# Spreading the first image's gates without the transpose, and the second group's transposes ahead of the other spreads

## The chip, the cores and the metric

One core of one Trainium2 chip runs the whole kernel. The metric is the time of one execution in device microseconds (us); lower is better. Five engines work side by side, each through its own queue in program order, and meet only at semaphores: PE (TensorE, matmuls and transposes), DVE (VectorE), ACT (ScalarE), POOL (GpSimd) and SP (SyncE, which issues DMAs).

## The reference

The input is eight images of 32 channels and 16 x 16 points. Three layers follow one another: attention over all points of an image with a residual and a group norm; attention in windows of 16 tokens with four heads; and a feed-forward layer of eight experts, of which each token uses its two best. The change lies in the last one:

```python
router_probs = softmax(x @ router_w + router_b)          # x: layer-normed tokens (8, 256, 32)
top_p, top_i = top_k(router_probs, 2)
top_p = top_p / sum(top_p)
expert_out = einsum('bnd,edc->bnec', x, expert_w) + expert_b
gathered = take_along_axis(expert_out, top_i[..., None], axis=2)
t = t + einsum('bnk,bnkc->bnc', top_p, gathered)
```

The kernel does not gather. For each token it makes eight gates, one for each expert, of which six are zero, multiplies the token's 32 channels by each gate, and multiplies the 256 gated values by all expert weights.

## The kernel before

Eight images are two groups (g = 0, 1) of four images (b = 0 to 3). Four images of 32 channels fill the 128 partitions, and the 256 tokens of an image lie in the free dimension as two halves of 128. Everything is in float32. All code is written by hand for each engine; the order of the calls at the end of an engine's block is the order of its queue, and nothing reorders it. An engine whose next instruction waits for a semaphore does nothing else meanwhile.

A matmul call in float32 leaves two records in the trace, a transpose call one.

The expert layer, for one group, runs through these steps:

- `copy` on PE copies the centred tokens of each image to all 128 partitions, four times over (the rows are 4 experts x 32 channels); `copied_tokens` on ACT takes them out of PSUM into `copied`.
- DVE makes the gates in some twenty short steps, both groups interleaved; `share_scaled` (L1016) is the last and signals `gate_ready`. In `gate` tokens are partitions, and the columns are half, image and expert.
- `turn_gates` on PE (L483) transposes the gates, so that (image, expert) become partitions and tokens columns; `turned_gates` on ACT (L711) takes them out of PSUM into `gate_t` and signals `gate_t_ready`.
- `spread_gates` on PE (L506) multiplies a constant matrix of zeros and ones by `gate_t`, which repeats each gate over the 32 partitions of its expert. Each image and each chunk k of four experts is one matmul call on 32 rows of the array; the four images use four different row groups. The table `SPREAD_AT` says which PSUM bank takes which image.
- Images 0 to 2: `apply_gate` on DVE (L1022) reads the spread gates out of PSUM, multiplies them by `copied` and writes `gated`. Image 3: `spread_gates3` on ACT (L715) copies the spread gates into `spread3`, and `apply_gate3` on POOL (L275) multiplies.
- `experts` on PE (L533) sums over all 256 gated rows; `expert_bias` (L522) adds the biases by `gate_t`; `finish` on DVE (L1032) adds the residual, and SP stores the result, a DMA for each group.

The tail of the queues before, in their order:

```python
# PE
copy(0, 1); copy(1, 1); turn_gates(0); spread_gates(0); turn_gates(1)
expert_bias(0); spread_gates(1); expert_bias(1); experts(0); experts(1)
# ACT
copied_tokens(0, 1); turned_gates(0); copied_tokens(1, 1)
spread_gates3(0); turned_gates(1); spread_gates3(1)
# DVE
share_scaled(1); apply_gate(0, 0), (0, 1), (0, 2), (1, 0), (1, 1), (1, 2); finish(0); finish(1)
```

Of the kernel before, what the change touches and what calls it, by code (L numbers as in the profile page):

```python
# [18 lines left out]
P = 128  # L19
B, C, HH, WW = 8, 32, 16, 16  # L20
T = HH * WW
GB = P // C
GROUPS = B // GB
HALVES = T // P
# [17 lines left out]
CHUNKS = EXPERTS * C // P  # L42
# [35 lines left out]
def build(nc, x, packs, out):  # L78
# [3 lines left out]
    with ExitStack() as ctx:  # L82
# [6 lines left out]
        def sem(name):  # L89
            return ctx.enter_context(nc.semaphore(name))  # L90
# [4 lines left out]
        def const(part, name):  # L95
            a, b = columns(part, name)
            return packed[part][:, a:b]
# [5 lines left out]
        ident, ones, gather4, center, mean32, head_of_k, own_window, allowed, member4, rank = (  # L103
            const("second", n) for n in LAYOUT["second"])
# [56 lines left out]
        def routes(name, inner=EXPERTS):  # L161
            return per_group(name, [P, TOK, inner] if inner > 1 else [P, TOK])
# [9 lines left out]
        gate = routes("gate", C)  # L172
# [8 lines left out]
        bank = [ctx.enter_context(nc.psum_tensor(f"bank_{g}", [P, 4, 512], F32)) for g in range(GROUPS)]  # L181
# [4 lines left out]
        loaded = {part: sem(f"{part}_loaded") for part in LAYOUT}  # L186
# [19 lines left out]
        logit_done, top2_ready, exp2_ready, gate_ready, gate_t_done, gate_t_ready = (  # L206
            sem(n) for n in ("logit_done", "top2_ready", "exp2_ready", "gate_ready", "gate_t_done",
                             "gate_t_ready"))
# [5 lines left out]
        spread3_done, spread3_ready, gated3_ready = (sem(n) for n in ("spread3_done", "spread3_ready", "gated3_ready"))  # L214
# [17 lines left out]
        CENTER_BANK, LN_VAR_BANK = [0, 3], 1  # L232
        Q1_BANK, K1_BANK, SCORE1_BANK, PV1_BANK = 2, 3, 2, 2
        LOGIT_BANK, GATE_T_BANK, EXPERT_BANK = 2, 2, 0
        SPREAD_AT = [[(0, 1), (0, 2), (0, 3), (1, 1)], [(1, 2), (1, 3), (0, 1), (1, 1)]]
        COPY_BANK = [1, 3]

        block = ctx.enter_context(nc.Block())
# [57 lines left out]
        def _(pe):  # L296
            mm = nc.tensor.matmul
# [185 lines left out]
            def turn_gates(g):  # L483
                pe.wait_ge(gate_ready, g + 1)
                for half in range(HALVES):
                    last = nc.tensor.transpose(bank[g][:, GATE_T_BANK, half * P:(half + 1) * P],
                                               gate[g][:, half * GB:(half + 1) * GB, :], ident)
                last.then_inc(gate_t_done, 1)
# [11 lines left out]
            def spread_gate(g, b, k):  # L500
                rows = slice(b * C, (b + 1) * C)
                at_g, at = SPREAD_AT[g][b]
                return mm(bank[at_g][:, at, k * T:(k + 1) * T], spread[rows, k, :], gate_t[g][rows, :],  # L503
                          start=True, stop=True)

            def spread_gates(g):  # L506

                pe.wait_ge(gate_t_ready, g + 1)
                pe.wait_ge(copied_ready[g], 2)
                if g == 0:  # L510
                    pe.wait_ge(copied_ready[1], 1)
                    pe.wait_ge(loaded["fifth"], 16)
                else:
                    pe.wait_ge(spread3_ready, 1)
                    pe.wait_ge(gated_ready[0], CHUNKS)
                for k in range(CHUNKS):
                    for b in (3, 0, 1, 2):
                        spread_b = spread_gate(g, b, k)
                        if k == CHUNKS - 1:
                            spread_b.then_inc(spread3_done if b == 3 else spread_done[g], 1)  # L520

            def expert_bias(g):  # L522

                mm(bank[g][:, EXPERT_BANK, 0:T], expert_b, gate_t[g][:], start=False, stop=False)
# [71 lines left out]
            copy(0, 1)  # L596
            copy(1, 1)
            turn_gates(0)
            spread_gates(0)
            turn_gates(1)  # L600
            expert_bias(0)
            spread_gates(1)
            expert_bias(1)
            experts(0)
            experts(1)
# [2 lines left out]
        def _(act):  # L608
# [106 lines left out]
            def spread_gates3(g):  # L715
                act.wait_ge(spread3_done, g + 1)
                at_g, at = SPREAD_AT[g][3]
                act.activation(spread3[g][:], bank[at_g][:, at, :], ACT.Copy).then_inc(spread3_ready, 1)  # L718
# [52 lines left out]
        def _(dve):  # L771
# [250 lines left out]
            def apply_gate(g, b):  # L1022
                dve.wait_ge(copied_ready[g], b // 2 + 1)
                dve.wait_ge(spread_done[g], b + 1)
                shape = [P, CHUNKS, T]
                at_g, at = SPREAD_AT[g][b]
                v.tensor_tensor(gated[g][:, b * CHUNKS:(b + 1) * CHUNKS, :],  # L1027
# [208 lines left out]
```

## Time and profile before

| | |
|---|---|
| time, median of 3 runs | 59.69 us (59.22 to 61.15) |
| the profiled execution | 59.74 us |
| its span, first to last instruction | 57.8 us |
| mean granted TensorE clock | 0.996 of full speed |
| PE busy | 47.1 us (81%) |
| DVE busy | 38.4 us (66%) |
| ACT busy | 30.1 us (52%) |
| POOL busy | 9.1 us (16%) |

The profiled execution's time is 1.9 us more than its span, and stands 0.05 us above the median. The stage that the change touches begins at 47.7 us of the span, when the first group's gates are ready. Busy shares are averages over stages with different limits; in this last stage no engine is busy throughout, and what counts is which wait ends last.

### The profile page before, as it was taken

How to read it: one execution, taken by the hardware profiler on the slowest of the kernel's cores; microseconds unless marked ns; L12 is line 12 of the kernel's file. 1: busy time of each engine (PE TensorE's matmuls, PEld its weight loads, DVE VectorE, ACT ScalarE, POOL GpSimd, SP SyncE). 2: the span in 40 equal slices, each digit the busy share in tenths (PEclk: the TensorE clock that was granted, in tenths of full speed). 3: DMA queues.
4: the chain of work that ended last, by engine and by line, in shares of the span. 5: the costliest groups of instructions: out<-in, count | busy, mean ns of one | idle time of the engine just before them, and what ended most of it. 6: DMA issues, size and time to landing. Idle time of an engine off the chain costs nothing.

```text
span 57.8 us, 1530 instructions
## 1 busy us (share of the span) xinstructions
PE 47.1 (81%) x613; PEld 34.3 (59%) x613; DVE 38.4 (66%) x108; ACT 30.1 (52%) x86; POOL 9.1 (16%) x18
## 2 busy tenths in 40 slices
PE   2989993897898988985766999879999986989610
PEld 1647862694656566525465998558898844463300
DVE  0000649999999497406957999993368997489530
ACT  0803028999796208285794099286751856513000
POOL 3029993002001000000000000000000000086200
PEclk9999999999999999999999999999999999999998
DMA  0653993000000000000000000000000000000022
GB/s 0 153 168 58 378 388 152 0 0 0 0 11 0 0 0 0 0 0 0 0 6 0 17 0 11 0 0 11 0 0 0 0 0 0 0 0 0 0 91 91
DMA packets 1446, 2.22 MB, mean 38 GB/s; under 512 B 160, under 2 KB 1056, under 8 KB 1440
## 3 DMA queue, kind: packets, MB, share of 16 engines
q1 hardware_dynamic: 1152, 1.93, 9.8%
q10 hardware_dynamic: 288, 0.20, 1.1%
q8 instruction: 4, 0.07, 0.5%
q14 instruction: 2, 0.02, 0.1%
HBM read 1.87 MB, written 0.26 MB: 37 GB/s over the span
## 4 chain that ended last, share of the span: by engine, by line
PE 38%; DVE 28%; ACT 18%; DMA 5%; issue 5%; DVEq 0%; ACTq 0%
ACT prob L625 8%; DMA pack_first<-in_pack_first 5%; ACT q L684 5%; PE bank L503 4%; PE bank L360 4%; PE bank L315 3%; PE bank L349 3%; PE bank L465 3%; DVE gated L1027 2%; PE bank L316 2%; DVE prob L911 2%; DVE shifted L898 2%; PE bank L448 2%; PE bank L404 2%; DVE sum L903 2%
## 5 line engine op out<-in xcount | busy, mean ns | idle before, releaser
L279 POOL TENSOR_TENSOR gated<-spread,copied 128x512 f32<-128x512 f32 x2 | 2.6, 1278 | 33.7 <-ACT spread L718 33.7
L625 ACT ACTIVATE prob<-bank,neg_max 128x256 f32<-128x256 f32 x16 | 7.4, 476 | 0.5 <-DVE neg_max L801 0.3
L801 DVE TENSOR_REDUCE neg_max<-bank 128x2 f32<-128x512 f32 x8 | 5.4, 683 | 0.8 <-PE bank L336 0.7
L792 DVE TENSOR_SCALAR q<-bank,pack_first 128x256 f32<-128x256 f32 x2 | 1.0, 484 | 6.4 <-PE bank L316 6.4
L349 PE MATMUL bank<-pack_second,prob 128*128 128x128 f32 x32 | 4.6, 281 | 0.5 <-ACT prob L625 0.5
L1027 DVE TENSOR_TENSOR gated<-bank,copied 128x512 f32<-128x512 f32 x6 | 3.8, 684 | 1.3 <-PE bank L503 1.3
L349 PEld LDWEIGHTS bank<-pack_second,prob 128*128 128x128 f32 x32 | 3.4, 140 | 1.8 <-ACT prob L625 1.0
L806 DVE COPY prob_t<-bank 128x512 f32<-128x512 f32 x6 | 3.9, 667 | 0.0
L434 PE MATMUL bank<-pack_third,ln_out 128*32 128x128 f32 x128 | 3.7, 273 | 0.0
L496 PE MATMUL bank<-centered,pack_fourth 128*128 128x256 f32 x16 | 3.6, 379 | 0.0
L684 ACT ACTIVATE q<-bank 32x256 f32<-32x256 f32 x8 | 3.0, 374 | 1.2 <-PE bank L426 1.0
L620 ACT ACTIVATE k<-bank,pack_first 128x256 f32<-128x256 f32 x2 | 0.9, 473 | 4.9 <-PE bank L315 4.9
L434 PEld LDWEIGHTS bank<-pack_third,ln_out 128*32 128x32 f32 x128 | 3.4, 110 | 0.1
L690 ACT ACTIVATE v<-bank 128x512 f32<-128x512 f32 x4 | 2.3, 588 | 2.3 <-PE bank L434 2.3
L303 PE MATMUL bank<-warm 128*128 128x256 bf16 x11 | 2.5, 415 | 1.1 <-POOL warm L255 1.1
L448 PE MATMUL bank<-k,q 128*64 128x64 f32 x64 | 2.3, 225 | 1.3 <-ACT q L684 1.3
L625 ACT ACTIVATION_READ_ACCUMULATOR prob<-bank,neg_max 128x1 f32 x16 | 3.3, 207 | 0.0
L496 PEld LDWEIGHTS bank<-centered,pack_fourth 128*128 128x128 f32 x16 | 3.0, 190 | 0.4
L336 PE MATMUL bank<-k,q 32*128 32x256 f32 x32 | 2.3, 399 | 1.2 <-DVE v L797 1.2
L722 ACT ACTIVATE copied<-bank 128x512 f32<-128x512 f32 x4 | 2.4, 591 | 1.5 <-PE bank L496 1.5
L448 PEld LDWEIGHTS bank<-k,q 128*64 128x64 f32 x64 | 2.0, 138 | 1.8 <-ACT q L684 1.8
L503 PE MATMUL bank<-gate_t,pack_fifth 32*128 32x256 f32 x32 | 2.3, 399 | 0.7 <-ACT gate_t L713 0.7
(120 smaller groups left out, 104.9 us busy)
## 6 DMA issues: line engine op xcount, KB each, us to landing
pack_third<-in_pack_third SPq DMA_DIRECT2D x1, 624.0 KB, 4.0
pack_second<-in_pack_second SPq DMA_DIRECT2D x1, 337.0 KB, 2.8
pack_fourth<-in_pack_fourth SPq DMA_DIRECT2D x1, 288.0 KB, 4.2
x_in<-in_x SPq DMA_DIRECT2D x2, 128.0 KB, 2.9
out_tokens<-result SPq DMA_DIRECT2D x2, 128.0 KB, 1.7
pack_first<-in_pack_first ACTq DMA_DIRECT2D x1, 132.0 KB, 3.0
pack_fifth<-in_pack_fifth SPq DMA_DIRECT2D x1, 128.0 KB, 3.9
pack_values<-in_pack_values ACTq DMA_DIRECT2D x1, 64.0 KB, 3.1
```

Of the source, the lines that this page charges most:

```text
L279: pool.tensor_tensor(gated[g][:, 3 * CHUNKS:, :], spread3[g][:], copied[g][:, 3, :].unsqueeze(1).broadcast_to([P, CHUNKS, T]), ALU.mult)\
L303: mm(bank[0][:, FILL_BANK, 0:T], warm[:, 0:P], warm[:], start=True, stop=True)
L349: last = nc.tensor.transpose(bank[g][:, b, col:col + P], prob0[g][:, half, b, to * P:(to + 1) * P], ident)
L434: last = mm(bank[g][h * PAIR:(h + 1) * PAIR, n, (p % 4) * P:(p % 4 + 1) * P], tokens, wv1[:, h * P:(h + 1) * P], start=True, stop=True)
L448: last = mm(scores[side * half:(side + 1) * half, q, :, s, :], q1[g][:, w, :, :], k1[g][:, w, :, :], start=True, stop=True)
L496: last = mm(bank[g][:, COPY_BANK[n], j * T:(j + 1) * T], copies[:, 2 * n + j, :], centered[g][:], start=True, stop=True)
L503: return mm(bank[at_g][:, at, k * T:(k + 1) * T], spread[rows, k, :], gate_t[g][rows, :], start=True, stop=True)
L625: act.activation(prob0[g][:, half, b, :], bank[g][:, b, half * T:(half + 1) * T], ACT.Exp, bias=neg_max0[g][:, half, b:b + 1], accum_out=s ...
L684: act.activation(q1[g][rows, :, b, :], bank[g][rows, Q1_BANK, 0:T].rearrange("p (w t) -> p w t", w=WINDOWS), ACT.Copy, scale=float(HD) ** ...
L801: v.tensor_reduce(neg_max0[g][:, :, b], bank[g][:, b, :].rearrange("p (h t) -> p h t", h=HALVES), AX, ALU.max, negate=True).then_inc(max0_ ...
L806: v.tensor_copy(prob0_t[g][:, b, :, :], bank[g][:, b, :]).then_inc(turned0_dve[g], 1)
L1027: v.tensor_tensor(gated[g][:, b * CHUNKS:(b + 1) * CHUNKS, :], bank[at_g][:, at, :].rearrange("p (k t) -> p k t", k=CHUNKS), copied[g][:, ...
```

## The change

The first image of the first group no longer goes through the transpose. A new function, `spread_first_image`, takes each gate column of that image (128 tokens in the partitions) as the stationary operand, repeated 32 times, and the identity matrix as the moving one: the product has 32 equal rows, which are that gate for 128 tokens. That is two halves x two chunks x four experts = 16 matmul calls, each on all 128 rows and 32 columns of the array, in place of 2 of the former kind. It waits for `gate_ready` and one copy of the tokens, not for `gate_t`.

On PE the second group's `turn_gates` moves ahead of the first group's other spreads; these are now images 3, 1 and 2. In the second group images 3, 0 and 1 are spread first, and image 2 by itself afterwards, because images 2 and 3 change banks in `SPREAD_AT` and only image 2's bank waits for ACT's `spread_gates3(0)`. ACT, DVE, POOL and SP keep their order.

```diff
-        SPREAD_AT = [[(0, 1), (0, 2), (0, 3), (1, 1)], [(1, 2), (1, 3), (0, 1), (1, 1)]]
+        SPREAD_AT = [[(0, 1), (0, 2), (0, 3), (1, 1)], [(1, 2), (1, 3), (1, 1), (0, 1)]]
...
-            def spread_gates(g):
-
-                pe.wait_ge(gate_t_ready, g + 1)
-                pe.wait_ge(copied_ready[g], 2)
-                if g == 0:
-                    pe.wait_ge(copied_ready[1], 1)
-                    pe.wait_ge(loaded["fifth"], 16)
-                else:
-                    pe.wait_ge(spread3_ready, 1)
-                    pe.wait_ge(gated_ready[0], CHUNKS)
+            def spread_first_image():
+
+                pe.wait_ge(gate_ready, 1)
+                pe.wait_ge(copied_ready[0], 1)
+                at_g, at = SPREAD_AT[0][0]
+                for half in range(HALVES):
+                    for k in range(CHUNKS):
+                        for e in range(GB):
+                            own = gate[0][:, half * GB, k * GB + e:k * GB + e + 1].broadcast_to([P, C])
+                            last = mm(bank[at_g][e * C:(e + 1) * C, at, k * T + half * P:k * T + (half + 1) * P],
+                                      own, ident, start=True, stop=True)
+                last.then_inc(spread_done[0], 1)
+
+            def spread_images(g, images):
+
                 for k in range(CHUNKS):
-                    for b in (3, 0, 1, 2):
+                    for b in images:
                         spread_b = spread_gate(g, b, k)
                         if k == CHUNKS - 1:
                             spread_b.then_inc(spread3_done if b == 3 else spread_done[g], 1)
+
+            def spread_gates0():
+
+                pe.wait_ge(gate_t_ready, 1)
+                pe.wait_ge(copied_ready[0], 2)
+                pe.wait_ge(copied_ready[1], 1)
+                pe.wait_ge(loaded["fifth"], 16)
+                spread_images(0, (3, 1, 2))
+
+            def spread_gates1():
+
+                pe.wait_ge(gate_t_ready, 2)
+                pe.wait_ge(copied_ready[1], 2)
+                pe.wait_ge(gated_ready[0], CHUNKS)
+                spread_images(1, (3, 0, 1))
+                pe.wait_ge(spread3_ready, 1)
+                spread_images(1, (2,))
...
             turn_gates(0)
-            spread_gates(0)
+            spread_first_image()
             turn_gates(1)
+            spread_gates0()
             expert_bias(0)
-            spread_gates(1)
+            spread_gates1()
             expert_bias(1)
```

PE's queue from the first group's transposes to the second group's biases, before. L486 is `turn_gates`, L503 the spreads, L524 `expert_bias`; a bank's number is that of its group of banks, and `gate_t_0` is the first group's.

```order
L486 MATMUL bank_0<-pack_second,gate_0 128x128
L503 MATMUL bank_1<-gate_t_0,pack_fifth 128x256 [waits copied_ready_1,fifth_loaded,copied_ready_0,gate_t_ready]
L503 MATMUL bank_0<-gate_t_0,pack_fifth 128x256 x3
L503 MATMUL bank_1<-gate_t_0,pack_fifth 128x256
L503 MATMUL bank_0<-gate_t_0,pack_fifth 128x256 x3
L486 MATMUL bank_1<-pack_second,gate_1 128x128 [waits gate_ready]
L486 MATMUL bank_1<-pack_second,gate_1 128x128
L524 MATMUL bank_0<-gate_t_0,pack_third 128x256
L503 MATMUL bank_1<-gate_t_1,pack_fifth 128x256 [waits spread3_ready,gated_ready_0,copied_ready_1,gate_t_ready]
```

The same stretch of PE's queue with the change. L515 is `spread_first_image`, and `expert_bias` has become L546.

```order
L486 MATMUL bank_0<-pack_second,gate_0 128x128
L515 MATMUL bank_0<-pack_second,gate_0 32x128 [waits copied_ready_0,gate_ready]
L515 MATMUL bank_0<-pack_second,gate_0 32x128 x15
L486 MATMUL bank_1<-pack_second,gate_1 128x128 [waits gate_ready]
L486 MATMUL bank_1<-pack_second,gate_1 128x128
L503 MATMUL bank_1<-gate_t_0,pack_fifth 128x256 [waits copied_ready_1,fifth_loaded,copied_ready_0,gate_t_ready]
L503 MATMUL bank_0<-gate_t_0,pack_fifth 128x256 x2
L503 MATMUL bank_1<-gate_t_0,pack_fifth 128x256
L503 MATMUL bank_0<-gate_t_0,pack_fifth 128x256 x2
L546 MATMUL bank_0<-gate_t_0,pack_third 128x256
L503 MATMUL bank_0<-gate_t_1,pack_fifth 128x256 [waits gated_ready_0,copied_ready_1,gate_t_ready]
```

The 16 new products and the second group's two transposes now stand ahead of the spreads that read `gate_t_0`, where these came right behind the first group's transposes.

ACT's queue in the same stretch, with the change (before it is the same, with other line numbers). L736 is `turned_gates`, L745 `copied_tokens`, L741 `spread_gates3`.

```order
L745 ACTIVATE copied_0<-bank_0 128x512 [waits copy_done_0]
L736 ACTIVATE gate_t_0<-bank_0 128x256 [waits gate_t_done]
L745 ACTIVATE copied_1<-bank_1 128x512 [waits copy_done_1]
L741 ACTIVATE spread3_0<-bank_1 128x512 [waits spread3_done]
L736 ACTIVATE gate_t_1<-bank_1 128x256 [waits gate_t_done]
L741 ACTIVATE spread3_1<-bank_0 128x512 [waits spread3_done]
```

Nothing moved here: the copy of the second group's transposed gates still stands behind the first group's `spread_gates3`.

## Rows read from the trace of the kernel before

**Rows 1.** Chain of waits that ended last, from 48 us: start us, us, what.

```profile
48.20 0.39 ACT gate_t L713
...
48.64 1.14 PE bank L503 x13
...
49.80 0.60 ACT spread L718
50.40 0.28 ACT gate_t L713
...
50.78 1.24 PE bank L503 x16
...
52.06 0.09 DVE gated L1027
...
54.09 1.10 PE bank L528 x16
...
55.22 0.48 DVE result L1034
```

**Rows 2.** Who waited for whom, 47.5 to 56 us: total, times, longest.

```profile
ACT spread L718 <- PE bank L503: 2.0, 2, 1.2
DVE gated L1027 <- PE bank L503: 1.3, 2, 1.1
```

**Rows 3.** Timeline of ACT, 48 to 53 us: start, us, what, [idle before <-releaser].

```profile
48.20 0.38 ACT L713 ACTIVATE gate_t<-bank 128x256 f32<-128x256 f32 x1 [0.81 <-PE bank L486]
...
49.80 0.60 ACT L718 ACTIVATE spread<-bank 128x512 f32<-128x512 f32 x1 [0.73 <-PE bank L503]
50.29 0.38 ACT L713 ACTIVATE gate_t<-bank 128x256 f32<-128x256 f32 x1
51.91 0.60 ACT L718 ACTIVATE spread<-bank 128x512 f32<-128x512 f32 x1 [1.24 <-PE bank L503]
```

**Rows 4.** Timeline of DVE, 48 to 56 us.

```profile
48.66 0.23 DVE L1019 TENSOR_TENSOR gate<-gate,token_rstd 128x64 f32<-128x64 f32 x1
49.94 1.89 DVE L1027 TENSOR_TENSOR gated<-bank,copied 128x512 f32<-128x512 f32 x3 [1.05 <-PE bank L503]
52.06 1.89 DVE L1027 TENSOR_TENSOR gated<-bank,copied 128x512 f32<-128x512 f32 x3 [0.23 <-PE bank L503]
53.86 0.47 DVE L1034 SCALAR_TENSOR_TENSOR result<-bank,pack_first,tok 128x256 f32<-128x256 f32 x1
```

**Rows 5.** Timeline of PE, 47.5 to 55.6 us.

```profile
47.73 0.44 PE L486 MATMUL bank<-pack_second,gate 128*128 128x128 f32 x2 [0.29 <-DVE gate L1019]
48.64 1.15 PE L503 MATMUL bank<-gate_t,pack_fifth 32*128 32x256 f32 x16 [0.47 <-ACT gate_t L713]
49.71 0.44 PE L486 MATMUL bank<-pack_second,gate 128*128 128x128 f32 x2
49.99 0.60 PE L524 MATMUL bank<-gate_t,pack_third 128*128 128x256 f32 x2
50.78 1.15 PE L503 MATMUL bank<-gate_t,pack_fifth 32*128 32x256 f32 x16 [0.20 <-ACT gate_t L713]
51.86 0.70 PE L524 MATMUL bank<-gate_t,pack_third 128*128 128x256 f32 x2
52.48 1.07 PE L528 MATMUL bank<-gated,pack_fourth 128*32 128x256 f32 x16
```

**Rows 6.** Line 434, the window layer's values: ns min/median/max, first and last start.

```profile
L434 PEld LDWEIGHTS bank<-pack_third,ln_out x128: 106/110/110, 32.1 to 35.4; 128*32 128x32 f32 x128
L434 PE MATMUL bank<-pack_third,ln_out x128: 272/273/297, 32.1 to 35.5; 128*32 128x128 f32 x128
```

**Rows 7.** Timeline of PE, 35.50 to 35.76 us, where two shapes meet.

```profile
35.31 0.51 PE L434 MATMUL bank<-pack_third,ln_out 128*32 128x128 f32 x12
35.75 0.48 PE L398 MATMUL bank<-tok,pack_second 128*128 128x256 f32 x1
```

**Rows 8.** Timeline of POOL, 48 to 56 us, the second group.

```profile
52.59 1.28 POOL L279 TENSOR_TENSOR gated<-spread,copied 128x512 f32<-128x512 f32 x1 [0.83 <-ACT spread L718]
```

## The prediction, made before the changed kernel ran

> **What bounds the kernel now.** I read the page first, for the share of each engine and the chain that ended last, then the last ten microseconds of that chain in order of time, then the timelines of ACT, DVE and PE over the same stretch, and last the forms of matmul elsewhere in the program that resemble the new ones.
>
> The chain is to be read from its end. The result waits for PE's expert matmuls (54.09), these for DVE's gating, and DVE's second group for PE's spread of that group (50.78 to 52.02). That spread waits for ACT's copy of the transposed gates, and here lies the point of the case: the chain passes through ACT's `spread` at 49.80 before it comes to ACT's `gate_t` at 50.40 [rows 1]. The second group's gates were ready on DVE at 48.66 + 0.23 = 48.89 [rows 4], but their copy stood in ACT's queue behind the copy of image 3 of the first group, and that copy waited for PE's first spread, which ended at 48.64 + 1.15 = 49.79 [rows 3, 5]. So the end of the kernel hangs on the start of the first group's spread (48.64), by this path: PE spread, ACT `spread`, ACT `gate_t` (0.49 after the start of `spread`), PE spread of the second group, DVE.
>
> DVE, too, waits for the first spread: it sits idle for 1.05 until 49.94, and then only 0.23 between its two groups [rows 2, 4]. The three gatings of a group are (1.89 - 0.69) / 2 = 0.60 apart, with 0.69 for a single one (that is the usual mean of the line, 684 ns on the page; 1.89 holds three of them overlapped). A look at DVE alone would say that its six gatings in a row are the bound and that an earlier first one moves all of them. The gap of 0.23 says otherwise: DVE has caught up with its supply before the second group begins, so the second group's start is set by PE, not by the first gating.
>
> **What the change takes and adds, part by part.** The sum is made against the profiled execution (59.74, of which 57.8 is span); the median of the runs is 0.05 lower.
>
> *The new products.* 16 calls are 32 records, on 128 rows and 32 columns, with 128 columns streamed. The nearest row has just this form: line 434, 128 records, four column tiles side by side, 31 steps of four from 32.1 to 35.5, which is 0.11 for four records [rows 6]. 32 records are 8 steps: 8 x 0.11 = 0.88. The one thing that no row shows is the stationary operand: one gate column read 32 times, where line 434 reads 32 neighbours. Its cost lies between the pace of four side by side (0.88 in all) and one record after another, a weight load of 110 ns each [rows 6], 32 x 0.11 = 3.52. I take 0.88, since the form of tile and stream is that of line 434 and the load moves the same count of values.
>
> *The changes of form.* PE now goes from 128 x 128 tiles to 128 x 32, back, and then to 32 x 128. What such a change costs is seen where line 434 ends: 12 records, three steps from 35.31, should give the engine free at 35.31 + 3 x 0.11 = 35.64, and the next form began at 35.75: 0.11 [rows 7]. At least it is nothing, if the engine hides it behind the wait; at most it is somewhat more than 0.11. I take 0.11 each time.
>
> *The path on PE, step by step.* The first group's two transposes begin at 47.73 as before. A pair of transposes holds PE for 0.28 (49.71 to 49.99 [rows 5]). Then a change of form: the products begin at 47.73 + 0.28 + 0.11 = 48.12 and are issued by 49.00. Another change: the second group's transposes begin at 49.11. Their gates are ready at 48.89 [rows 4], so PE does not wait for them; were the products faster, it would. Then 0.28 and a third change: the first group's other spreads begin at 49.50. Before, they began at 48.64, as soon as ACT's `gate_t` was there [rows 1, 5]. They now stand 0.86 later, behind work that they don't need.
>
> *The spreads themselves.* Three images in place of four save nothing: the four run on different rows of the array, 16 records in 1.15 [rows 5], which is four steps, and three images need four steps too. So the spread ends 0.86 later.
>
> *What hangs on them.* ACT's `spread` moves from 49.80 to 50.66 and, 0.49 later, `gate_t` of the second group from 50.29 to 51.15, for ACT's order is unchanged: that PE has the transposes done earlier (49.11 + 0.44 = 49.55, against 49.71 + 0.44 = 50.15) is of no use, since ACT is stuck in its wait for image 3. The second group's spread moves from 50.78 to 51.64, DVE's second group from 52.06 to 52.92, the expert matmuls from 54.09 to 54.95 and everything behind them by as much. POOL's second product, 52.59 + 1.28 = 53.87 [rows 8], moves to 54.73 and stays just ahead of DVE's end, 53.95 + 0.86 = 54.81.
>
> *The gain.* The first gating needs only the new products. The last of them starts at about 48.89 and takes 0.27 [rows 6], so it ends at 49.16; DVE starts 0.15 after PE's end (49.79 to 49.94), at 49.31 instead of 49.94, and DVE's gates are finished by then. This gain of 0.63 ends at once: the second gating needs the other spreads, which end at 49.50 + 1.15 = 50.65, so it starts at 50.80, where before it started at 49.94 + 0.60 = 50.54. DVE's group ends at 50.80 + 0.60 + 0.69 = 52.09, and waits 0.83 for 52.92 in place of 0.23.
>
> *The second image 2 by itself.* Its four records come after those of the three others and can share only the last step with them, so PE holds the rows for three steps more; a step is a quarter of 50.78 to 51.86 less the change of form, (1.08 - 0.11) / 4 = 0.24: +0.65 to +0.97 for three or four steps with a step of 0.22 to 0.24. DVE needs image 2 only 1.20 after image 0, so this is covered there. On PE it pushes the biases and the first group's experts: 52.48 + 0.86 + 0.72 = 54.06, and these hold PE for 1.07 less the overlap of the last step (0.38) plus one step, 0.91, until 54.97. DVE's data for the second group's experts come at 54.95. The cover is thus just used up; I count 0, and up to 0.3 for the range.
>
> The sum: 59.74 + 0.86 = 60.60 for an execution like the profiled one, 60.55 for one like the median.
>
> A rule of the Trainium skill speaks for more ("TensorE: Matmul & The Clock Gate", Part 3, The mechanism): a weight load overlaps with a running matmul only where the row groups differ. The new products all use all four row groups, so by it each load would stand alone, and the products would take about the 3.52 above. The trace does not bear this out for line 434, where 128 loads of 110 ns (14 in sum) went by in 3.4 beside the matmuls [rows 6]; no row shows it for a repeated column.
>
> **The rivals.**
> 1. *The products do not run side by side* (slower). Speaks for it: the repeated column, which no row shows; against it: the form of line 434. At one record at a time they take 3.52 in place of 0.88, all of it on the path: 60.55 + 2.64 = 63.2. From 0.038 a record on, against 0.028, it is over 2% slower. This is also what the rule on weight loads would give.
> 2. *The change does what it says* (faster): the earlier first gating carries through, six gatings follow one another from 49.31, the last ends at 49.31 + 5 x 0.60 + 0.69 = 53.00 in place of 53.95, and the time is 58.75. It needs the second group's spread done by about 51.0; ACT's order stands against it, and with it the second spread can't even begin then. It would have to be that ACT's image 3 isn't waited for.
> 3. *The changes of form are hidden*: the products begin at 48.01 and are out by 48.89, the transposes start at 48.94, the spreads at 49.22, or at 49.12 if their first step fills faster behind running work than after an idle stretch (its four steps took 0.97 where 0.86 is the steady pace). The delay is 0.48 to 0.58: 60.2.
> 4. *PE's tail becomes the bound*: image 2 alone, the second biases and the first group's experts end after DVE: 60.6 to 60.9.
>
> **How the numbers follow.** The forecast with a delay between 0.7 and 1.0 has 0.55, rival 3 0.17, rival 4 0.15, rival 1 0.08 and rival 2 0.03; 0.02 is left for what I don't see. The range: from 60.2 (rival 3) less 0.3, as single runs of the kernel lie from 59.22 to 61.15, to 60.9 (rival 4) plus 0.3: 59.9 to 61.2. Over 2% slower means 60.9 or more: rival 1 and the top of rival 4 with the spread of the runs, 0.15. Over 2% faster means 58.5, which even rival 2 does not quite reach: 0.02. Within 2%, about what a measurement of this kernel can tell from no change: 0.83.
>
> **What would show it right or wrong.** In the profile after: 32 new records in about 0.9 to 1.1, from 48.1; ACT's `spread` of the first group at 50.66 (49.80 before) with a longer wait for PE ahead of it; DVE's first gating near 49.3, alone, then an idle stretch of some 0.8 until 50.8, and one of 0.8 ahead of the second group; the second group's expert matmuls at about 54.95. The prediction fails if ACT's `gate_t` of the second group comes earlier than 50.29 in spite of its place in the queue, or if the new products take 0.04 a record and more.

## The result and the profile after

The changed kernel took 60.7 us in the median of 4 runs (60.38 to 61.37), against 59.79 us of the kernel before; the ratio is 1.0245 with an interval of 1.018 to 1.031. So it is slower by more than the noise; whether by more than 2% is not settled, since the interval reaches across that line. The ratio, here and below, compares runs in the fast state alone; the two medians, over all runs, are 1.5% apart. The forecast was 60.55 us in a range of 59.9 to 61.2, which holds the time, but with 0.83 for "within 2%", and the ratio lies above that.

The profiled execution took 60.97 us with a span of 59.1 us, at a mean granted clock of 0.996 as before. This is the chain of waits that ended last in it; it answers to [rows 1].

```profile
48.16 0.44 PE bank L486 x2
48.60 1.01 PE bank L515 x32
49.62 0.37 PE bank L486 x2
49.98 1.07 PE bank L503 x10
...
51.08 0.60 ACT spread L741
51.67 0.28 ACT gate_t L736
...
52.00 1.28 PE bank L503 x16
```

Before, the chain entered PE's first spread through ACT's copy of the first group's transposed gates. Now it runs on PE without a break from the transposes (48.16) through the new products (L515) and the second group's transposes to the spread. Behind that it is the same as before, through ACT's copy of image 3 and only then its copy of the second group's gates.

The timeline of all engines in the same execution (start, us, what, idle before); it answers to [rows 3 to 5].

```profile
48.16 0.44 PE L486 MATMUL bank<-pack_second,gate 128*128 128x128 f32 x2 [0.28 <-DVE gate L1042]
...
48.53 1.08 PE L515 MATMUL bank<-pack_second,gate 128*32 128x128 f32 x32
...
49.55 0.44 PE L486 MATMUL bank<-pack_second,gate 128*128 128x128 f32 x2
49.78 0.69 DVE L1050 TENSOR_TENSOR gated<-bank,copied 128x512 f32<-128x512 f32 x1 [0.45 <-PE bank L515]
...
49.91 1.14 PE L503 MATMUL bank<-gate_t,pack_fifth 32*128 32x256 f32 x12
...
51.08 0.60 ACT L741 ACTIVATE spread<-bank 128x512 f32<-128x512 f32 x1 [1.56 <-PE bank L503]
51.22 1.29 DVE L1050 TENSOR_TENSOR gated<-bank,copied 128x512 f32<-128x512 f32 x2 [0.75 <-PE bank L503]
51.57 0.38 ACT L736 ACTIVATE gate_t<-bank 128x256 f32<-128x256 f32 x1
...
52.00 1.17 PE L503 MATMUL bank<-gate_t,pack_fifth 32*128 32x256 f32 x16 [0.32 <-ACT gate_t L736]
...
53.10 0.70 PE L546 MATMUL bank<-gate_t,pack_third 128*128 128x256 f32 x2
...
53.30 1.89 DVE L1050 TENSOR_TENSOR gated<-bank,copied 128x512 f32<-128x512 f32 x3 [0.80 <-PE bank L503]
...
56.47 0.48 DVE L1057 SCALAR_TENSOR_TENSOR result<-bank,pack_first,tok 128x256 f32<-128x256 f32 x1 [0.89 <-PE bank L550]
```

Since the two executions differ ahead of this stage, times here are best counted from the first group's transposes: 47.73 before, 48.16 now. On that clock the first gating starts 0.59 earlier (49.78 - 48.16 = 1.62, against 49.94 - 47.73 = 2.21). The other spreads start 0.84 later (1.75 against 0.91), ACT's `spread` follows at 2.92 against 2.07, DVE's second group at 5.14 against 4.33. From the transposes to the start of the last result the stage takes 56.47 - 48.16 = 8.31 us, against 55.22 - 47.73 = 7.49: 0.82 more. DVE now waits three times (0.45, 0.75 and 0.80), where it waited twice (1.05 and 0.23).

So 0.82 us of the difference between the two profiled executions, 60.97 - 59.74 = 1.23, lie in the stage of the change, and 0.43 in front of it, where both kernels do the same. Those 0.43 are complete by 8 us: the second group's first projections (line 315) start at 7.60 before and at 8.03 now, and from there to the first group's gate transposes it is 40.13 us in both. What the change costs and what only this execution cost is what the experiments had to part.

### The profile page after: what moved, and what is told of

Its sections match the earlier page's. It is cut to its first block, busy times and chain, and to the rows that moved or that the text cites. A ratio compares the mean times of both kernels' runs of the same rounds, so it can differ in the third digit from the quotient of the medians.

```text
span 59.1 us, 1586 instructions
## 1 busy us (share of the span) xinstructions
PE 48.7 (82%) x641; PEld 35.5 (60%) x641; DVE 38.5 (65%) x108; ACT 30.1 (51%) x86; POOL 9.1 (15%) x18
## 4 chain that ended last, share of the span: by engine, by line
PE 41%; DVE 27%; ACT 17%; DMA 5%; issue 5%; DVEq 0%; ACTq 0%
ACT prob L648 8%; DMA pack_first<-in_pack_first 5%; ACT q L707 4%; PE bank L503 4%; PE bank L360 4%; PE bank L315 3%; PE bank L349 3%; PE bank L465 2%; PE bank L336 2%; DVE gated L1050 2%; PE bank L316 2%; DVE prob L934 2%; DVE shifted L921 2%; PE bank L448 2%; PE bank L404 2%
## 5 line engine op out<-in xcount | busy, mean ns | idle before, releaser
L745 ACT ACTIVATE copied<-bank 128x512 f32<-128x512 f32 x4 | 2.4, 591 | 1.5 <-PE bank L496 1.5
L336 PEld LDWEIGHTS bank<-k,q 32*128 32x128 f32 x32 | 1.8, 225 | 1.6 <-issue 1.3
```

The source lines that it names most:

```text
L336: scored = mm(bank[g][:, b, half * T:(half + 1) * T], q0[g][rows, half * P:(half + 1) * P], k0[g][rows, :], start=True, stop=True)
```

## The experiments

The stage of each run is counted as above, and its change to before is set against the ratio that was timed.

| kernel | stage, us | other spreads start at | change of the stage / 59.7 us | ratio timed (95% interval) |
|---|---|---|---|---|
| before | 7.49 | 0.91 | | |
| changed kernel | 8.31 | 1.75 | +1.4% | 1.0245 (1.018 to 1.031) |
| changed kernel, again | 8.30 | 1.75 | +1.4% | 1.017 (1.008 to 1.026) |
| ACT's copies exchanged | 7.91 | 1.75 | +0.7% | 1.0057 (1.001 to 1.010) |
| and the first biases later | 7.68 | 1.74 | +0.3% | 0.9999 (0.995 to 1.005) |
| PE as before, ACT's copies exchanged | 7.32 | 0.91 | -0.3% | 0.9957 (0.988 to 1.003) |
| products alone | 7.93 | 1.38 | +0.7% | 1.008 (1.003 to 1.013) |
| transposes alone | 8.17 | 1.59 | +1.1% | 1.0073 (1.002 to 1.012) |
| image 2 with the rest | 8.30 | 1.74 | +1.4% | 1.0116 (1.005 to 1.018) |
| products twice | 9.17 | 2.61 | +2.8% | 1.024 (1.018 to 1.030) |

**The changed kernel again.** No edit.

> The changed kernel itself, in five rounds beside the kernel before on one chip. The stage is counted from the first group's gate transposes to the last result: 55.22 - 47.73 = 7.49 us before, 56.47 - 48.16 = 8.31 us after. Theory: only the queue order in this stage costs, 0.82 us, and what else stood between the two profiled executions (the stage began 0.43 us later) is the draw of one execution; then the ratio is 1.014 and the stage begins anywhere from 47.7 to 48.2. Rival: the change also costs ahead of its stage; then the stage begins near 48.16 again and the ratio is 1.020 to 1.025.

The timeline of PE and DVE, first transposes and last result:

```profile
48.42 0.44 PE L486 MATMUL bank<-pack_second,gate 128*128 128x128 f32 x2 [0.28 <-DVE gate L1042]
...
56.72 0.48 DVE L1057 SCALAR_TENSOR_TENSOR result<-bank,pack_first,tok 128x256 f32<-128x256 f32 x1 [0.88 <-PE bank L550]
```

The stage is 8.30 us again, the ratio 1.017 (1.008 to 1.026). The stage began at 48.42 here, outside the 47.7 to 48.2 of the theory and beyond the rival's 48.16. PE lost this time at 40 us, in a pause ahead of the last 31 of the 128 records of line 465, for which the profile names no wait (timeline of PE):

```profile
40.38 0.46 PE L465 MATMUL bank<-prob_t,v 128*32 128x32 f32 x31 [0.79 <-issue]
```

Neither the profile of before nor the first profile of the changed kernel has this pause, so this execution bears witness for the stage alone. In the profiled executions of the other experiments the stage began anywhere between 46.79 and 48.05, with the same code ahead of it. The rival, a cost in front of the stage, is not settled by this run: the ratio's interval holds the values of both.

**ACT's two copies exchanged.**

```diff
-            spread_gates3(0)
-            turned_gates(1)
+            turned_gates(1)
+            spread_gates3(0)
```

> The changed kernel with one exchange in ACT's queue: the second group's copy of the transposed gates ahead of the first group's spread of image 3. Theory (ACT's copy is held up behind image 3, whose spread PE does later): the copy runs some 1.2 us earlier, PE then reaches the second group's spread as soon as the first group's biases are through, 3.45 us after the stage's start in place of 3.84, and the stage takes 7.92 us, 0.39 less than the 8.31 of the changed kernel; ratio to before 1.007. Rival (the new products or the spread of image 2 by itself make PE's tail the bound): no change, 8.31 us and 1.014.

The timeline of PE, ACT and DVE:

```profile
47.34 0.44 PE L486 MATMUL bank<-pack_second,gate 128*128 128x128 f32 x2 [0.28 <-DVE gate L1042]
...
49.19 0.38 ACT L736 ACTIVATE gate_t<-bank 128x256 f32<-128x256 f32 x1 [0.51 <-PE bank L486]
50.16 0.70 PE L546 MATMUL bank<-gate_t,pack_third 128*128 128x256 f32 x2
...
50.78 1.24 PE L503 MATMUL bank<-gate_t,pack_fifth 32*128 32x256 f32 x16
...
55.25 0.48 DVE L1057 SCALAR_TENSOR_TENSOR result<-bank,pack_first,tok 128x256 f32<-128x256 f32 x1 [0.88 <-PE bank L550]
```

ACT now copies the second group's gates 1.85 us after the stage's start (3.41 in the changed kernel), and PE's second spread follows the biases (L546) at 3.44 with no wait named ahead of it. The stage is 7.91, 0.40 less, as expected: half of the loss went through ACT's queue. What is left is that PE itself is late.

**And the first group's biases behind the second spread.**

```diff
             spread_gates0()
-            expert_bias(0)
             spread_gates1()
+            expert_bias(0)
             expert_bias(1)
```

> As the run with ACT's two copies exchanged, and the first group's biases on PE moved behind the second group's spread. Theory: the second group's spread follows right behind the first's, 2.72 us after the stage's start, DVE's second group is then no longer starved and starts 4.26 us after it (4.33 before the change, 5.14 with it), and the stage takes 7.45 us if DVE sets the end, 7.7 us if PE's tail does (image 2, both biases and the first group's experts behind one another); ratio 0.999 to 1.004. Rival (products as such are what costs): 8.31 us.

The timeline of PE and DVE:

```profile
47.39 0.44 PE L486 MATMUL bank<-pack_second,gate 128*128 128x128 f32 x2 [0.28 <-DVE gate L1042]
...
49.13 2.94 PE L503 MATMUL bank<-gate_t,pack_fifth 32*128 32x256 f32 x28
...
50.44 3.08 DVE L1050 TENSOR_TENSOR gated<-bank,copied 128x512 f32<-128x512 f32 x5 [0.74 <-PE bank L503]
...
53.06 1.93 PE L550 MATMUL bank<-gated,pack_fourth 128*32 128x256 f32 x32
...
55.07 0.48 DVE L1057 SCALAR_TENSOR_TENSOR result<-bank,pack_first,tok 128x256 f32<-128x256 f32 x1 [0.38 <-PE bank L550]
```

DVE now runs five gatings without a gap and ends at 53.52, 6.13 after the stage's start; before it was 53.95 - 47.73 = 6.22. Yet the stage takes 7.68: PE's tail, with both groups' experts in one piece (32 records from 53.06), has become the bound, the upper of the two cases expected. Even with DVE no longer starved, the first image's head start is worth nothing in the end.

**PE's order as before, ACT's copies exchanged.** No new products; all four images of the first group are spread first, as before. To let ACT's copies change places, the second group's spread is split by the banks it waits for.

```diff
-            spread_first_image()
-            turn_gates(1)
-            spread_gates0()
+            spread_gates0()
+            turn_gates(1)
...
-                spread_images(0, (3, 1, 2))
+                spread_images(0, (3, 0, 1, 2))
...
-                pe.wait_ge(gated_ready[0], CHUNKS)
-                spread_images(1, (3, 0, 1))
+                spread_images(1, (0, 1))
+                pe.wait_ge(gated_ready[0], CHUNKS)
+                spread_images(1, (3,))
...
-            spread_gates3(0)
-            turned_gates(1)
+            turned_gates(1)
+            spread_gates3(0)
```

> The order on PE of the kernel before, with no new products, but with the changed kernel's split of the second group's spread by banks (images 0 and 1, then 3, then 2), so that ACT's two copies can be exchanged. Theory: without work ahead of the first spread ACT's copy gains only the 0.1 us between its place behind image 3 and the end of its transposes, and the stage takes 7.38 us in place of 7.49; ratio 0.998. Rival (the split of the second spread is what costs in the changed kernel, 0.65 us or more on PE): the stage takes 8.1 us, ratio 1.01.

The timeline of PE, DVE and POOL:

```profile
46.79 0.44 PE L486 MATMUL bank<-pack_second,gate 128*128 128x128 f32 x2 [0.29 <-DVE gate L1042]
...
49.01 3.83 DVE L1050 TENSOR_TENSOR gated<-bank,copied 128x512 f32<-128x512 f32 x6 [1.05 <-PE bank L503]
...
49.69 1.61 PE L503 MATMUL bank<-gate_t,pack_fifth 32*128 32x256 f32 x16
50.21 2.71 POOL L279 TENSOR_TENSOR gated<-spread,copied 128x512 f32<-128x512 f32 x2 [33.55 <-ACT spread L741]
...
51.23 0.70 PE L547 MATMUL bank<-gate_t,pack_third 128*128 128x256 f32 x2
...
54.11 0.48 DVE L1057 SCALAR_TENSOR_TENSOR result<-bank,pack_first,tok 128x256 f32<-128x256 f32 x1 [0.63 <-PE bank L551]
```

Six gatings in a row, and the shortest stage of all, 7.32 us, 0.17 less than before. The split in three pieces does cost PE time, 51.23 - 49.69 = 1.54 from the second spread to the biases against 51.86 - 50.78 = 1.08 before, but it does not lengthen the stage. The ratio is 0.9957, with 1 inside its interval: better by the trace, but not by a difference that these timings can tell. POOL's two products now end at 52.92, 0.08 behind DVE (52.84), so a further gain on DVE would have met POOL.

**The products alone.**

```diff
             spread_first_image()
-            turn_gates(1)
             spread_gates0()
+            turn_gates(1)
             expert_bias(0)
```

> The changed kernel with the second group's transposes put back behind the first group's spreads; only the new products stay ahead of them. Times are counted from the first group's transposes. Theory (the end follows the start of the first group's other spreads): these start 1.39 us after the transposes, 0.91 before the change and 1.75 with it, so the stage takes 7.49 + 0.48 = 7.97 us; ratio to before 1.008. Rival (the repeated column or the products as such are dear): 8.2 us or more.

The timeline of PE and DVE:

```profile
47.52 0.44 PE L486 MATMUL bank<-pack_second,gate 128*128 128x128 f32 x2 [0.28 <-DVE gate L1042]
...
48.90 1.14 PE L503 MATMUL bank<-gate_t,pack_fifth 32*128 32x256 f32 x12
...
55.45 0.48 DVE L1057 SCALAR_TENSOR_TENSOR result<-bank,pack_first,tok 128x256 f32<-128x256 f32 x1 [0.88 <-PE bank L550]
```

1.38 and 7.93 us: 0.47 later at the spread, 0.44 longer in all.

**The earlier transposes alone.**

```diff
             turn_gates(0)
-            spread_first_image()
             turn_gates(1)
             spread_gates0()
...
-                spread_images(0, (3, 1, 2))
+                spread_images(0, (3, 0, 1, 2))
```

> The changed kernel without the new products: image 0 is spread with the three others as before, but the second group's transposes stay ahead. Theory: PE now waits for the second group's gates, which are ready about 1.20 us after the first group's transposes, and the spreads start at 1.58 us in place of 0.91; the stage takes 7.49 + 0.67 = 8.16 us, so that the earlier transposes alone, which add no work, cost more than the products alone; ratio 1.011. Rival (the products cause the loss): 7.49 us.

The timeline of PE and DVE:

```profile
47.06 0.44 PE L486 MATMUL bank<-pack_second,gate 128*128 128x128 f32 x2 [0.28 <-DVE gate L1041]
...
48.28 0.44 PE L486 MATMUL bank<-pack_second,gate 128*128 128x128 f32 x2 [0.78 <-DVE gate L1041]
...
48.65 1.15 PE L503 MATMUL bank<-gate_t,pack_fifth 32*128 32x256 f32 x16
...
55.23 0.48 DVE L1056 SCALAR_TENSOR_TENSOR result<-bank,pack_first,tok 128x256 f32<-128x256 f32 x1 [0.88 <-PE bank L550]
```

This adds no work, and yet costs most of the loss: 8.17 us, 0.68 more. PE stands idle for 0.78 in front of two transposes whose gates aren't there yet, while ready spreads queue behind them. In the changed kernel this wait can't be seen, since the products fill it. The two parts don't add up, 0.44 + 0.68 against 0.82, because the products lie in the same wait.

**Image 2 of the second group with the rest.**

```diff
-                spread_images(1, (3, 0, 1))
                 pe.wait_ge(spread3_ready, 1)
-                spread_images(1, (2,))
+                spread_images(1, (3, 0, 1, 2))
```

> The changed kernel with image 2 of the second group spread together with the three others, behind the same wait. Theory (the wait for ACT's copy of image 3 has long ended when PE gets there): no difference, 8.31 us. Rival (image 2 by itself holds PE's rows for three more steps, as the sum feared): PE's tail is 0.65 us shorter; the stage stays 8.31 us only if DVE covered it all.

The timeline of PE and DVE:

```profile
47.49 0.44 PE L486 MATMUL bank<-pack_second,gate 128*128 128x128 f32 x2 [0.29 <-DVE gate L1041]
...
51.32 1.15 PE L503 MATMUL bank<-gate_t,pack_fifth 32*128 32x256 f32 x16 [0.32 <-ACT gate_t L735]
52.40 0.70 PE L545 MATMUL bank<-gate_t,pack_third 128*128 128x256 f32 x2
...
55.79 0.48 DVE L1056 SCALAR_TENSOR_TENSOR result<-bank,pack_first,tok 128x256 f32<-128x256 f32 x1 [0.88 <-PE bank L549]
```

From the spread to the biases it is 52.40 - 51.32 = 1.08, and 53.10 - 52.00 = 1.10 in the changed kernel: image 2 by itself costs PE 0.02, not 0.65. The stage is 8.30.

**The products twice.**

```diff
-                for half in range(HALVES):
+                for half in list(range(HALVES)) * 2:
```

> The changed kernel with the 16 products issued twice, with the same result. Theory: they lie on the path in full, 32 records more in eight steps of 0.109 us, so the first group's other spreads start at 1.75 + 0.87 = 2.62 us and the stage takes 9.18 us; ratio 1.029. Rival (part of the products hides behind the wait for the second group's gates or behind other work): less than 9.0 us.

The timeline of PE and DVE:

```profile
48.05 0.44 PE L486 MATMUL bank<-pack_second,gate 128*128 128x128 f32 x2 [0.28 <-DVE gate L1042]
48.41 1.95 PE L515 MATMUL bank<-pack_second,gate 128*32 128x128 f32 x64
...
57.22 0.48 DVE L1057 SCALAR_TENSOR_TENSOR result<-bank,pack_first,tok 128x256 f32<-128x256 f32 x1 [0.88 <-PE bank L550]
```

1.95 - 1.08 = 0.87 more for the products and 0.87 more for the stage: all of it is on the path. The ratio timed, 1.024, is that of the first timing of the changed kernel, whose stage is 0.86 us shorter. Both can't measure the stage alone.

This execution, too, paused at line 465, ahead of the same 31 records (timeline of PE):

```profile
40.01 0.46 PE L465 MATMUL bank<-prob_t,v 128*32 128x32 f32 x31 [0.51 <-issue]
```

Of the profiled executions, two of the seven with the new products have this pause, and none of the three without. That is too few to say whether the longer program brings it about.

## Where the prediction held and where it failed

- **What bounds.** Held. The end follows the start of the first group's other spreads: over all runs in which ACT and the biases keep their order, later by 0.47, 0.68, 0.84 and 1.70 at the spread, the stage is longer by 0.44, 0.68, 0.82 and 1.68.
- **The new products.** Held, 0.88 put in. Line 515 of the changed kernel, weight loads and matmuls, to be read against [rows 6]:

```profile
L515 PEld LDWEIGHTS bank<-pack_second,gate x32: 105/110/110, 48.5 to 49.2; 128*32 128x32 f32 x32
L515 PE MATMUL bank<-pack_second,gate x32: 272/273/296, 48.5 to 49.3; 128*32 128x128 f32 x32
```

  The repeated column loads in the same 110 ns, and 32 records start within 0.8 us. Loads of 110 ns that ran one after another would add up to 3.5, so rival 1 did not come about; with the products twice, 32 records more cost 0.87. The rule of the Trainium skill that the prediction weighed ("TensorE: Matmul & The Clock Gate", Part 3, The mechanism) does not hold for this form either.
- **The changes of form.** Held, 0.11 put in each time. The steps from transposes to products, to transposes, to spreads took 0.37, 1.02 and 0.36 (0.39, 0.99 and 0.39 put in), so rival 3, which hid them, did not come about.
- **The spreads of three images, ACT, DVE and POOL.** Held: ACT's `spread` 0.85 later on the stage's clock, DVE's second group 0.81, and 0.86 put in for both. The first gating came 0.59 earlier (0.63 put in) and the gain ended at the second, as said.
- **Image 2 by itself.** Wrong in its working: three to four steps more on PE, against 0.02 us measured. In the changed kernel its four records took no step of their own. (With the second spread in three pieces, in the run with PE's order as before, PE did take 0.46 longer.) The feared tail (rival 4) was not there. It did no harm, since the sum counted 0.
- **How the numbers follow.** This is the step that failed. The sum gave 0.86 us, 1.4%; the chances then put 0.83 on "within 2%, about what a measurement of this kernel can tell from no change", and 0.15 on "over 2% slower". But the timings tell less than 2% from no change: their intervals reach 0.5 to 0.9% to either side, and the three timings with this stage, 1.018 to 1.031, 1.008 to 1.026 and 1.005 to 1.018, all lie above 1. Most of the first one lies above 2%. The size of the cost was not at fault in the stage itself, which is 0.82 and 0.81 us longer in the two profiled executions of this code. What the first ratio has beyond that, 1.1% or some 0.6 us, lies outside the stage, and its cause stays open.

  The runs offer two candidates. One is the scatter of the stage's start between executions: it lay 0.43 later in the profiled execution after than before, ahead of any changed instruction, and over all profiled executions it lies from 46.79 to 48.42. With such a spread, and the 2% line at 1.2 us, more than 0.15 belonged on the far side of it. For chance speak two more timings of the same stage, 1.017 and 1.0116, on both sides of 1.4%; twice the products, with no larger ratio than 1.024; and the medians of the first timing, 1.5% apart. The other candidate is PE's pause at line 465, 0.79 and 0.51 us, seen only in kernels with the new products, but not in the first profile of the changed kernel. Chance is the likelier reading, not shown: no set of runs times the part ahead of the stage by itself.

Rival 2, that the change does what it says, missed for the reason given, ACT's order and PE's; the run in which ACT's copies are exchanged and the first biases come later no longer starves DVE, and still takes 7.68 us against 7.49 before, since PE's tail takes DVE's place.

## What to carry to other kernels

An early start for one consumer is worth nothing if the work that gives it stands in an in-order queue ahead of what sets the end; follow the moved work's queue to the next one that waits (here PE, then ACT, then PE again) before counting the gain. Moving an instruction up in a queue moves its wait up too: the two transposes alone, without a new instruction, cost 0.68 us. Where executions differ by more than the change, count from a fixed event ahead of it, and compare stages rather than spans.

## What the runs showed of the hardware

**PE's first matmuls.** The start of the stage differs between executions mostly because PE's first matmuls do. Line 323, the first layer's values, in the kernel before, the changed kernel and the run with PE's order as before (ns min/median/max, first and last start):

```profile
L323 PE MATMUL bank<-pack_values,x_in x8: 273/275/421, 5.7 to 8.9; 128*128 128x128 f32 x8
```

```profile
L323 PE MATMUL bank<-pack_values,x_in x8: 273/348/422, 5.6 to 9.3; 128*128 128x128 f32 x8
```

```profile
L323 PE MATMUL bank<-pack_values,x_in x8: 272/275/275, 4.8 to 8.0; 128*128 128x128 f32 x8
```

In the second execution half of these records are slow, up to 422 ns, in the third none is. Yet the granted clock of the microsecond from 5 to 6 is 1.00, the level of 2.4 GHz, in the first as in the third of them (busy time of PE, PEld, DVE, ACT, POOL; granted clock; DMA):

```profile
5.00:6.00 1.00, 1.00 (x5) 0.82 (x4) 0.01 (x1) 0.47 (x1) 1.00 (x3) 1.00 0.66 143
```

```profile
5.00:6.00 1.00, 0.79 (x12) 0.59 (x14) 0.81 (x2) 0.07 (x1) 1.00 (x2) 1.00 0.84 224
```

The same microsecond holds 5 matmul records in the one and 12 in the other. PE had run the warm-up matmuls before it in all of them. So the clock column does not show this slow start; the durations do. What slows these records is not shown. The delay is passed on whole: from the second group's first projections (line 315) to the stage's start it is 40.11 to 40.14 us in eight of the ten profiled executions.

**PE's pause at line 465.** In the other two, the repeat and the products twice, it is 41.10 and 40.83, with the pauses of 0.79 and 0.51 us shown above. In both, the transfer on the instruction queues that the eight others have between 34 and 36 us came between 37 and 38. That PE waited for its instructions there is a guess from this, not shown.
